# Last stage of a two-layer kernel: inverse sums on ScalarE, 32-row maxima, later weight waits, first normalisations in a pipeline

## The chip, the cores and the metric

The kernel runs on one core of a Trainium2 chip. The time is the device time of one execution in microseconds. A core has TensorE (PE, matmuls into PSUM, with weight loads shown apart as PEld), VectorE (DVE), ScalarE (ACT), GpSimd (POOL) and SyncE (SP, which issues the DMAs here). Each runs its own list of instructions in order, and they wait for each other by semaphores. TensorE runs at one of two granted clock levels, 1.2 or 2.4 GHz, which the profile gives as a share of full speed (0.50 or 1.00).

## The reference, cut to what matters

Two layers work on x, shape 4 x 512 x 128. The first (a state space mixer, then six pairs of local attention and feed-forward) is untouched. The second, in fp32:

```python
h = _layernorm(x, axis=-1) * (1 + ca) + sa
x = x + ga * _L1_attn_ref(h, ...)          # below
h = _layernorm(x, axis=-1) * (1 + cb) + sb
x = x + gb * _L1_ffn_ref(h, ...)           # shared expert + best 2 of 8 experts

# _L1_attn_ref: 8 heads of 32, keys and values through a latent of 64
q = (x @ Wq.T).reshape(b, t, N_HEADS, HEAD_DIM)
kv_latent = x @ Wkv_down.T
k = (kv_latent @ Wk_up.T).reshape(...); v = (kv_latent @ Wv_up.T).reshape(...)
scores = jnp.einsum('bqhd,bkhd->bhqk', q, k) * scale
attn = jax.nn.softmax(scores, axis=-1)
out = jnp.einsum('bhqk,bkhd->bqhd', attn, v)
return out.reshape(b, t, N_HEADS * HEAD_DIM) @ Wo.T
```

## The kernel before, in words

`build` (L2038) runs three stages one after the other: `mixer`, `local_layers` and `attention_and_experts` (L1296). Only the last changes; the two others end 2292 us into the profiled span. Data lies feature-major: 128 features on the partitions, 512 tokens of one batch row b (0 to 3) along the free axis.

At its start the last stage loads twelve weight tensors (L1450). TensorE, ScalarE and VectorE each begin with a wait for all of them. Then `start(step, slot)` runs a prologue: `slot(j)` does the layer norm of batch row j + 1 and the projection of row j. A layer norm takes a mean on TensorE (L1464, matmul with a constant matrix), a centring on VectorE (L1857), a square on ScalarE (L1706), a variance on TensorE (L1468), a logarithm and an exponential on ScalarE (L1710, L1714: the reciprocal root), a product on GpSimd (L1815) and four operations on VectorE (L1861 to L1872: one Newton step, then scale and shift). All four rows pass through one PSUM bank, so the mean of the next row waits until the variance of the last has been read. `project` (L1475 to L1487) makes the latent, queries, keys and values.

Attention goes in 8 groups n (a batch row and four of its heads), each with 4 key tiles kt. A step k = 4n + kt, from 0 to 31, does on TensorE:
- `key_scores`: for each of the four heads the negative row maximum is put into the bank as a product with one row of ones (L1547), and the scores of 128 keys against 512 queries are added (L1551). The four heads sit in four groups of 32 rows of the array.
- `query_scores` in two pairs (L1513), five steps ahead (LEAD), only to get the row maxima, which VectorE takes from PSUM (L1896). Both pairs use the same two banks, so a pair waits for the row maximum of the pair before.
- `times_v` of the step before (L1563); in the last step of a group the transposes of the maxima for the next (L1532).
- after a group `group_sums` (L1581), from weights that VectorE and GpSimd have added up (L1910, L1832). VectorE then takes the reciprocal (L1914) and scales the group's output (L1919) in `scale_outputs`, and `times_v` of the next group waits for that.

ScalarE takes the exponential (L1743, `weigh`) in two halves. A fixed table hangs further jobs on the steps, for each batch row b from step 9 + 8b: output projection (WO, L1589), mean, variance, refinement of the second layer norm, router (L1597), then the routing on VectorE in three parts (L1940 to L1971). PIECES puts the shared expert and the eight experts of rows 0 and 1 into steps 17 and 25, and those of rows 2 and 3 at the end (L1624, L1630, L1636, L1647, L1669).

Of the kernel before, what the change touches and what calls it, by code (L numbers as in the profile page):

```python
# [11 lines left out]
ALU = mybir.AluOpType  # L12
# [1283 lines left out]
def attention_and_experts(nc, t, XR, X, mod, PS, onesm, ident, epsc, out):  # L1296

    with ExitStack() as ctx:
# [3 lines left out]
        def sem(name):  # L1302
# [41 lines left out]
        zs = sb("c_zs", [P, HQ, L])  # L1344
        rz = sb("c_rz", [P, L])
# [38 lines left out]
        z_mm = sem("z_mm")  # L1384
        ao_ready = sem("ao_ready")
# [7 lines left out]
        sh_mm = sem("sh_mm")  # L1393
# [10 lines left out]
        WEIGHTS = [(aq, "aq"), (akd, "akd"), (akv, "akv"), (awo, "awo"), (rw, "rw"), (rb, "rb"), (ridx, "ridx"),  # L1404
                   (sw13, "sw13"), (sw2, "sw2"), (ew1, "ew1"), (ew2, "ew2"), (sel2, "sel2")]
# [19 lines left out]
        def start(step, slot):  # L1425

            for j in range(-2, 2):
                slot(j)
            step(-5)
            slot(2)  # L1430
            step(-4)
            step(-3)
            slot(3)
            for k in range(-2, END):
                step(k)
# [12 lines left out]
        def _(sp):  # L1448
            for dst, name in WEIGHTS:
                sp.dma_start(dst[:], t[name]).then_inc(weights, 16)  # L1450
            for b in range(B):
                sp.wait_ge(res_ready, b + 1)
                sp.dma_start(out[:, b, :], res[:]).then_inc(stored, 16)
# [4 lines left out]
        def _(pe):  # L1458
            pe.wait_ge(weights, 16 * len(WEIGHTS))
            pe.wait_ge(zeroed, 1)  # L1460

# [4 lines left out]
            def var(q, bank):  # L1466
                pe.wait_ge(ln_sq, q + 1)
                pe.matmul(PS[:, bank, :], onesm[:], lnsq[:], start=True, stop=True).then_inc(ln_var, 1)  # L1468

            def project(b):  # L1470
                if b:
                    pe.wait_ge(prj_out, OUTS * b)
                    pe.wait_ge(q_out, 2 * b)
                pe.wait_ge(h_ready, b + 1)
                pe.matmul(PS[0:AR, 2, :], akd[:], h1T[:, b % 2, :], start=True, stop=True).then_inc(prj_mm, 1)  # L1475
# [671 lines left out]
```

## Time and profile before

| | |
|---|---|
| median of 3 runs | 2773.96 us (2765.63 to 2775.41) |
| profiled execution | 2788.37 us, its span 2786.3 us |
| PE busy | 2504.4 us (90%) |
| DVE busy | 1919.0 us (69%) |
| ACT busy | 1541.9 us (55%) |
| POOL busy | 1131.7 us (41%) |
| mean granted clock of TensorE over the span | 0.92 |

Busy time is the time in which an engine has an instruction of its own at work; the shares are of the span. An engine's idle time costs something only where the chain that ends last passes through it. The ends of matmuls are modelled, and a busy TensorE is not one at its peak. The whole of the last stage lies in the final 494 us.

### The profile page before, as it was taken

What the parts mean: (1) busy time and instruction counts of PE and PEld (TensorE: products, weight loads), DVE (VectorE), ACT (ScalarE), POOL (GpSimd) and SP (SyncE); (2) the same over time, 40 slices, a digit from 0 to 9 for tenths busy, and PEclk for the clock granted to TensorE, in tenths of its full rate; (3) what the DMA queues carried; (4) which work ended last, traced back from release to release, by engine and by line L of the source; (5) the groups of instructions that cost most, each with busy time, mean ns of one, the idle gap of its engine ahead of it and who ended that gap; (6) DMA issues with size and microseconds to landing.
All of it is one profiled execution on the core that took longest, in us unless ns stands there. A gap on an engine that the chain in (4) does not pass through costs nothing. (4 is left out here: it accounts for less than half of the span.)

```text
span 2786.3 us, 85241 instructions
## 1 busy us (share of the span) xinstructions
PE 2504.4 (90%) x33716; PEld 1396.9 (50%) x33716; DVE 1919.0 (69%) x4218; ACT 1541.9 (55%) x3722; POOL 1131.7 (41%) x1296
## 2 busy tenths in 40 slices
PE   6696686999999999999999999999999967899888
PEld 3232233666666666666666666666666622323223
DVE  3654655888877788888877888778788824444553
ACT  3233223777777776667777777777777622222233
POOL 0110114655555555555555555555555500211220
PEclk9898797999999999999999999999999977756778
DMA  1000002222322232222222232223222200000000
GB/s 59 0 0 0 0 0 78 60 51 57 76 50 57 50 83 52 58 51 69 63 56 54 63 73 49 58 55 73 54 57 54 47 20 18 1 0 4 1 4 8
DMA packets 200537, 115.94 MB, mean 42 GB/s; under 512 B 31904, under 2 KB 191392, under 8 KB 199904
## 3 DMA queue, kind: packets, MB, share of 16 engines
q1 hardware_dynamic: 200160, 110.66, 16.8%
q8 instruction: 268, 4.39, 0.7%
q14 instruction: 109, 0.89, 0.1%
HBM read 23.42 MB, written 1.05 MB: 9 GB/s over the span
## 5 line engine op out<-in xcount | busy, mean ns | idle before, releaser
L1159 POOL TENSOR_TENSOR qka<-qkc,qks 128x512 f32<-128x512 f32 x384 | 487.4, 1269 | 486.2 <-DVE qks L1212 486.2
L1166 POOL TENSOR_TENSOR qkr<-qka,rnc 128x512 f32<-128x512 f32 x384 | 412.1, 1073 | 57.5 <-POOL rnc L1163 1.0
L857 PE MATMUL PS<-wqkv,xst 128*128 128x512 f32 x768 | 395.2, 596 | 19.0 <-DMA xst<-X 17.8
L1069 ACT ACTIVATE oT<-PS 128x256 f32<-128x256 f32 x384 | 147.8, 385 | 366.1 <-PE PS L952 366.1
L1205 DVE TENSOR_TENSOR qkc<-PS,rc 128x512 f32<-128x512 f32 x384 | 263.2, 686 | 120.6 <-ACT qksq L1036 117.1
L1212 DVE TENSOR_TENSOR qks<-PS,rs 128x256 f32<-128x256 f32 x768 | 286.1, 414 | 0.0
L878 PEld LDWEIGHTS PS<-vv,pT 64*32 64x32 f32 x9216 | 128.4, 106 | 306.1 <-issue 303.1
L1218 DVE TENSOR_REDUCE ssr<-qksq 128x8 f32<-128x512 f32 x384 | 259.3, 675 | 0.0
L891 PE MATMUL PS<-ident,qkr 128*128 128x128 f32 x1536 | 252.3, 287 | 1.9 <-DVE qks L1212 1.9
L1042 ACT ACTIVATE qkT<-PS 128x512 f32<-128x512 f32 x384 | 228.0, 594 | 19.3 <-PE PS L891 18.7
L902 PE MATMUL PS<-wqkv,xst 128*128 128x256 f32 x768 | 230.3, 382 | 0.0
L1036 ACT ACTIVATE qksq<-PS 128x512 f32<-128x512 f32 x384 | 222.8, 580 | 12.9 <-PE PS L857 12.7
L945 PE MATMUL PS<-oT,wog 128*128 128x256 f32 x768 | 217.1, 405 | 1.0 <-DVE on L1190 0.6
L1085 ACT ACTIVATE pex<-smd 128x256 f32<-128x256 f32 x384 | 157.2, 409 | 85.0 <-DVE smd L1235 81.8
L878 PE MATMUL PS<-vv,pT 64*32 64x65 f32 x9216 | 189.7, 222 | 15.9 <-ACT oT L1069 13.0
L1188 DVE RECIPROCAL zinv<-PS 128x4 f32<-128x4 f32 x384 | 69.3, 180 | 184.3 <-PE PS L878 183.3
L912 PE MATMUL PS<-ident,pex 128*128 128x128 f32 x768 | 149.6, 277 | 45.3 <-ACT pex L1085 45.1
L928 PE MATMUL PS<-qkT 64*32 64x64 f32 x12288 | 190.2, 222 | 0.0
L878 PE MATMUL PS<-vrow,pT 64*32 64x65 f32 x3072 | 182.0, 223 | 0.0
L891 PEld LDWEIGHTS PS<-ident,qkr 128*128 128x128 f32 x1536 | 161.5, 141 | 39.9 <-POOL qkr L1166 3.3
L396 POOL TENSOR_TENSOR dec<-dec,tri 128x256 f32<-128x256 f32 x64 | 46.4, 725 | 329.8 <-ACT dec L375 329.4
L1190 DVE TENSOR_TENSOR on<-PS,zinv 128x256 f32<-128x256 f32 x384 | 162.9, 424 | 13.3
(254 smaller groups left out, 4840.5 us busy)
## 6 DMA issues: line engine op xcount, KB each, us to landing
vv<-vrow SPq DMA_DIRECT2D x768, 65.0 KB, 2.1
vv<-vrow SPq DMA_DIRECT2D x576, 32.5 KB, 1.9
wqkv<-in_wqkv SPq DMA_DIRECT2D x24, 384.0 KB, 3.7
xst<-X SPq DMA_DIRECT2D x192, 32.0 KB, 1.9
fx<-XA SPq DMA_DIRECT2D x48, 128.0 KB
vv<-vrow SPq DMA_DIRECT2D x192, 16.2 KB, 1.8
wog<-in_wo SPq DMA_DIRECT2D x24, 128.0 KB, 2.6
w<-in_w SPq DMA_DIRECT2D x6, 341.0 KB, 3.1
```

Of the source, the lines that this page charges most:

```text
L857: pe.matmul(PS[:, BQK[u % 2], :], xst[:, tile, :], wqkv[:, g, 0:2 * GW], start=True, stop=True).then_inc(qk_mm, 1)
L878: mm = pe.matmul(PS[WIN * j:WIN * (j + 1), BO + e, m * (QD + 1):(m + 1) * (QD + 1)], pT[r:r + QD, u % 2, m, WIN * j:WIN * (j + 1)], vals[: ...
L891: mm = pe.transpose(PS[:, BQK[(u + 1) % 2], k * P:(k + 1) * P], qkr[:, u % 2, k // 2, (k % 2) * 2:(k % 2) * 2 + 2, :] .rearrange("p h d -> ...
L902: pe.matmul(PS[:, BVP, 0:GW], xst[:, tile, :], wqkv[:, g, 2 * GW:3 * GW], start=True, stop=True).then_inc(v_mm, 1)
L945: mm = pe.matmul(PS[:, BO + 1, HALFB:HALFB + 2 * P], wog[:, g, k, :], oT[:, k, lo:lo + 2 * P], start=(k == 0), stop=(k == HP - 1))
L1036: act.activation(qksq[:].rearrange("p a h d -> p (a h d)"), PS[:, BQK[u % 2], :], ACT.Square).then_inc(sq_out, 1)
L1042: act.activation(qkT[:, :, :, WIN + tile * P:WIN + (tile + 1) * P], PS[:, BQK[(u + 1) % 2], :].rearrange("p (a m n) -> p a m n", a=2, m=HP ...
L1159: pool.tensor_tensor(qka[:, slot], qkc[:, slot], qks[:, slot], ALU.add).then_inc(add_done, 1)
L1166: pool.tensor_tensor(qkr[:, slot].rearrange("p a h d -> p (a h) d"), qka[:, slot].rearrange("p a h d -> p (a h) d"), rnc[:, slot].unsqueez ...
L1205: v.tensor_tensor(qkc[:, u % 2], PS[:, BQK[u % 2], :].rearrange("p (a h d) -> p a h d", a=2, h=GH), rc[:, u % NT].unsqueeze(2).to_broadcas ...
L1212: ins = v.tensor_tensor(qks[:, u % 2, :, :, a:a + HW], x[:, :, :, c:c + HW], rs[:, u % NT, :, a:a + HW].unsqueeze(2).to_broadcast([P, 2, G ...
L1218: v.tensor_reduce(ssr[:], qksq[:].rearrange("p a h d -> p (a h) d"), AX.X, ALU.add).then_inc(sq_sum, 1)
```

## The change

1. `inverse_sums` on ScalarE takes the place of VectorE's reciprocal: 1/s as exp(-ln s).
2. The row maxima are added by a product over 32 rows (`sel2`, of which one row is ones and 31 are zero) instead of one row of `ones`.
3. Weights come in two parts, `FIRST` (three tensors) and the rest. The waits at the head of the three engines go; the first projection waits for `FIRST`, the first key scores for the rest, the first routing too.
4. The layer norms of the attention inputs get four buffers and three PSUM banks (`BLN`), and the prologue is written out per engine: three means, then three variances, and so on.
5. In the steps VectorE's refinement of the second layer norm is cut in two (`refine` between the row maxima, `normed` behind them). `eh`, `eg` and `res` lie in memory of earlier stages, and the shared expert counts on `eh_mm`.

```diff
-        lnc = sb("c_lnc", [P, 2, L])
-        lnsq = sb("c_lnsq", [P, L])
-        lnv = sb("c_lnv", [P, L])
-        lnr = sb("c_lnr", [P, 2, L])
-        lnu = sb("c_lnu", [P, L])
+        lnc = sb("c_lnc", [P, B, L])
+        lnsq = sb("c_lnsq", [P, B - 1, L])
+        lnr = sb("c_lnr", [P, B, L])
+        lnu = sb("c_lnu", [P, 2, L])
...
-        h1T = sb("c_h1T", [P, 2, L])
+        h1T = sb("c_h1T", [P, B, L])
...
-        eh = sb("eh", [P, 2, L])
-        eg = sb("eg", [P, 2, L])
-        res = sb("res", [P, L])
+        eh, eg = XA[:, 0:2, 0:L], XA[:, 2:4, 0:L]
+        res = X[:, 0, PADX:PADX + L]
...
+        FIRST = [(akd, "akd"), (aq, "aq"), (akv, "akv")]
+        WEIGHTS = [(sel2, "sel2"), (awo, "awo"), (rw, "rw"), (rb, "rb"), (ridx, "ridx"),
+                   (sw13, "sw13"), (sw2, "sw2"), (ew1, "ew1"), (ew2, "ew2")]
...
+        BLN = (7, 0, 1, 7)
...
         def _(pe):
-            pe.wait_ge(weights, 16 * len(WEIGHTS))
-            pe.wait_ge(zeroed, 1)
...
             def project(b):
                 if b:
                     pe.wait_ge(prj_out, OUTS * b)
                     pe.wait_ge(q_out, 2 * b)
+                else:
+                    pe.wait_ge(first_in, 16 * len(FIRST))
                 pe.wait_ge(h_ready, b + 1)
...
                 if js or pair:
                     pe.wait_ge(max_ready, 2 * js + pair)
+                else:
+
+                    pe.wait_ge(ln_vr, 3 * 2 + 1)
...
             def key_scores(k):
+                if k == 0:
+                    pe.wait_ge(weights, 16 * len(WEIGHTS))
+                    pe.wait_ge(zeroed, 1)
...
-                    pe.matmul(PS[:, BST + e, :], ones[r:r + 1, :], nmT[r:r + 1, n % 2, :],
+                    pe.matmul(PS[:, BST + e, :], sel2[r:r + AD, 0, :], nmT[r:r + AD, n % 2, :],
                               start=True, stop=False, tile_position=(r, 0))
...
-            start(step, slot)
+            for q in range(3):
+                pe.wait_ge(xr_ready, q + 1)
+                mean(q, BLN[q])
+            for q in range(3):
+                var(q, BLN[q])
+            pe.wait_ge(xr_ready, 4)
+
+            pe.wait_ge(ln_vr, 1)
+            mean(3, BLN[3])
+            project(0)
+            var(3, BLN[3])
+            project(1)
+            step(-5)
+            step(-4)
+            project(2)
+            step(-3)
+            step(-2)
+            project(3)
+            for k in range(-1, END):
+                step(k)
...
         def _(act):
-            act.wait_ge(weights, 16 * len(WEIGHTS))
...
+            def inverse_sums(n):
+                act.wait_ge(z_mm, n + 1)
+                act.activation(lz[:], PS[:, BSIDE, :], ACT.Ln).then_inc(rz_ready, 1)
+                act.wait_ge(rz_ready, 2 * n + 1)
+                if n:
+                    act.wait_ge(ao_ready, n)
+                act.activation(rz[:], lz[:], ACT.Exp, scale=-1.0).then_inc(rz_ready, 1)
...
             def step(k):
+                if k >= LEAD and k % NT == 1 and k // NT - 1 < GROUPS:
+                    inverse_sums(k // NT - 1)
                 b = job(k, REFINE)
...
+            for q in range(3):
+                square(q)
+            for q in range(3):
+                rstd(q, BLN[q])
+            square(3)
+            project(0)
+            rstd(3, BLN[3])
+            for b in range(1, B):
+                project(b)
...
         def _(v):
-            v.wait_ge(weights, 16 * len(WEIGHTS))
-            v.wait_ge(zeroed, 1)
-
...
             def scale_outputs(n):
-                v.wait_ge(z_mm, n + 1)
-                v.reciprocal(rz[:], PS[:, BSIDE, :]).then_inc(ao_ready, 1)
-                v.wait_ge(ao_ready, 2 * n + 1)
+                v.wait_ge(rz_ready, 2 * n + 2)
                 v.wait_ge(pv_mm, NT * (n + 1))
...
-                b = job(k, REFINE)
-                if b is not None:
-                    if b >= 2:
-                        v.wait_ge(ey_mm, NE * (b - 1))
-                    normed(B + b, side(b), hT[:, b % 2, :], mod[:, 1, 4, b:b + 1], mod[:, 1, 3, b:b + 1])
+                fed = job(k, REFINE)
+                if fed is not None:
+                    refine(B + fed, side(fed))
                 if js < STEPS:
                     row_max(js, 1)
+                if fed is not None:
+                    if fed >= 2:
+                        v.wait_ge(ey_mm, NE * (fed - 1))
+                    normed(B + fed, hT[:, fed % 2, :], mod[:, 1, 4, fed:fed + 1], mod[:, 1, 3, fed:fed + 1])
...
-            residual(0)
-            start(step, slot)
+            for q in range(3):
+                residual(q)
+            for q in range(3):
+                centre(q, BLN[q])
+            residual(3)
+            attention_input(0)
+            centre(3, BLN[3])
+            attention_input(1)
+            queries_out(0)
+            attention_input(2)
+            queries_out(1)
+            attention_input(3)
+            step(-5)
+            step(-4)
+            queries_out(2)
+            step(-3)
+            step(-2)
+            queries_out(3)
+            for k in range(-1, END):
+                step(k)
```

## Rows read from the trace of the kernel before

**Rows 1.** Busy time by stretch: bounds and length (us), busy us per engine, clock, DMA.

```profile
2292.70:2304.03 11.33, 0.00 (x0) 0.00 (x0) 0.00 (x0) 0.01 (x1) 1.56 (x3) 0.58 0.59 178
2304.03:2319.14 15.11, 8.18 (x9) 2.01 (x9) 6.50 (x9) 3.85 (x5) 1.27 (x1) 0.50 0.00 0
2319.14:2380.32 61.18, 50.36 (x124) 18.68 (x123) 27.23 (x32) 17.61 (x29) 3.80 (x3) 0.81 0.00 0
2380.32:2447.38 67.06, 62.89 (x309) 22.18 (x309) 33.95 (x27) 18.43 (x20) 14.09 (x6) 0.68 0.00 1
2447.38:2535.57 88.19, 88.16 (x300) 26.15 (x296) 42.20 (x52) 18.52 (x22) 15.30 (x7) 0.50 0.00 1
2535.57:2548.65 13.08, 13.08 (x41) 4.32 (x38) 7.49 (x10) 3.22 (x3) 2.35 (x1) 0.50 0.00 0
2572.91:2592.57 19.66, 18.66 (x114) 5.80 (x113) 12.96 (x13) 8.14 (x10) 5.93 (x3) 1.00 0.04 14
2592.57:2631.42 38.85, 35.78 (x152) 11.75 (x149) 21.87 (x33) 8.44 (x10) 7.05 (x3) 0.60 0.00 1
2631.42:2643.42 12.00, 8.58 (x41) 3.12 (x38) 8.17 (x14) 3.22 (x3) 2.34 (x1) 0.86 0.00 0
2673.03:2717.77 44.74, 34.84 (x164) 10.63 (x164) 28.79 (x41) 13.49 (x16) 11.86 (x6) 0.66 0.00 1
```

**Rows 2.** Chain that ended last, step 10: start, length (us), what.

```profile
2460.45 2.02 PE PS L1547 x8
2462.48 1.71 PE PS L1551 x8
2464.18 1.69 PE PS L1513 x4
2465.88 1.87 PE PS L1563 x8
2467.74 2.01 PE PS L1513 x4
```

**Rows 3.** Timeline of TensorE, first key-score matmuls of steps 2 to 5, 18, 19.

```profile
2394.65 0.70 PE L1547 MATMUL PS<-c_nmT,c_ones 1*128 1x512 f32 x2
...
2399.56 0.70 PE L1547 MATMUL PS<-c_nmT,c_ones 1*128 1x512 f32 x2
...
2405.48 0.70 PE L1547 MATMUL PS<-c_nmT,c_ones 1*128 1x512 f32 x2
...
2412.42 0.71 PE L1547 MATMUL PS<-c_nmT,c_ones 1*128 1x512 f32 x4
...
2572.91 1.14 PE L1547 MATMUL PS<-c_nmT,c_ones 1*128 1x512 f32 x8
2573.88 1.04 PE L1551 MATMUL PS<-c_qT,c_kT 32*128 32x512 f32 x8
...
2579.20 1.14 PE L1547 MATMUL PS<-c_nmT,c_ones 1*128 1x512 f32 x8
```

**Rows 4.** Groups from 2304 us on: count, busy us, mean ns, idle before.

```profile
L1896 DVE TENSOR_REDUCE c_nm<-PS 128x2 f32<-128x1024 f32 x64 | 78.4, 1225 | 122.9 <-PE PS L1513 122.9
L1743 ACT ACTIVATE prob<-PS 128x1024 f32<-128x1024 f32 x64 | 62.0, 1021 | 169.4 <-PE PS L1551 169.4
L1832 POOL TENSOR_TENSOR c_zs<-c_zs,prob 128x1024 f32<-128x1024 f32 x16 | 38.4, 2398 | 136.9 <-ACT prob L1743 136.9
L1914 DVE RECIPROCAL c_rz<-PS 128x512 f32<-128x512 f32 x8 | 26.8, 3352 | 1.4 <-PE PS L1581 1.3
L1710 ACT ACTIVATE c_lnv<-PS,epsc 128x512 f32<-128x512 f32 x8 | 5.5, 687 | 21.5 <-PE PS L1468 21.5
```

**Rows 5.** Timeline of TensorE in step 21: idle before, and its releaser.

```profile
2598.60 1.94 PE L1563 MATMUL PS<-prob,c_v 128*32 128x512 f32 x8 [2.86 <-DVE aoT L1919]
```

**Rows 6.** Timeline of VectorE in the routing of batch row 2.

```profile
2700.28 2.12 DVE L1941 TENSOR_TENSOR rt<-rt,rm 128x32 f32<-128x32 f32 x1
2702.43 0.19 DVE L1942 TENSOR_TENSOR rt<-rt,ridx 128x32 f32<-128x32 f32 x1
```

More of the change, by code:

```diff
@@ L1293, in _, with attention_and_experts @@
             v.wait_ge(ff_new, PHASES)
-def attention_and_experts(nc, t, XR, X, mod, PS, onesm, ident, epsc, out):
+def attention_and_experts(nc, t, XR, X, XA, mod, PS, onesm, ident, epsc, out):
     with ExitStack() as ctx:
@@ L1423, in pieces @@
             return [(int(x[0]), x[1]) for x in PIECES.get(k, "").split()]
[L1425 to L1435, printed above, removed]
+        BLN = (7, 0, 1, 7)
         def sums(k):
@@ L1448, in _ @@
         def _(sp):
+            for dst, name in FIRST:
+                sp.dma_start(dst[:], t[name]).then_inc(first_in, 16)
             for dst, name in WEIGHTS:
@@ L1452, in _ @@
                 sp.wait_ge(res_ready, b + 1)
-                sp.dma_start(out[:, b, :], res[:]).then_inc(stored, 16)
+                sp.dma_start(out[:, b, :], res).then_inc(stored, 16)
+            sp.wait_ge(first_in, 16 * len(FIRST))
             sp.wait_ge(weights, 16 * len(WEIGHTS))
@@ L1467, in var @@
                 pe.wait_ge(ln_sq, q + 1)
-                pe.matmul(PS[:, bank, :], onesm[:], lnsq[:], start=True, stop=True).then_inc(ln_var, 1)
+                pe.matmul(PS[:, bank, :], onesm[:], lnsq[:, q % (B - 1), :], start=True, stop=True).then_inc(ln_var, 1)
             def project(b):
@@ L1647, in piece @@
                             pe.matmul(PS[:, 2 * c + m, :], sw13[:, c, m * P:(m + 1) * P], hT[:, b % 2, :],
-                                      start=True, stop=True).then_inc(sh_mm, 1)
+                                      start=True, stop=True).then_inc(eh_mm, 1)
                 if x == "B":
@@ new lines, in project @@
+            def project(b):
+                act.wait_ge(prj_mm, PRJS * b + 1)
+                if b >= 2:
+                    act.wait_ge(prj_mm, PRJS * (b - 1))
+                act.activation(lat[:, b % 2, :], PS[0:AR, 2, :], ACT.Copy).then_inc(prj_out, 1)
+                for m in range(2):
+                    act.wait_ge(prj_mm, PRJS * b + m + 4)
+                    act.activation(kT[:, b, m, :], PS[:, 5 + m, :], ACT.Copy).then_inc(prj_out, 1)
+                for m in range(2):
+                    act.wait_ge(prj_mm, PRJS * b + m + 6)
+                    act.activation(vt[:, b, 2 * m:2 * m + 2, :].rearrange("p i n -> p (i n)"), PS[:, 2 + m, :],
+                                   ACT.Copy).then_inc(prj_out, 1)
@@ L1839, in step @@
                     add_weights(k - 1)
-            start(step, slot)
+            for q in range(B):
+                scaled_centred(q)
+            for k in range(-1, END):
+                step(k)
         @block.vector
         def _(v):
-            v.wait_ge(weights, 16 * len(WEIGHTS))
-            v.wait_ge(zeroed, 1)
             def residual(b):
@@ L1926, in route @@
             def route(b):
+                if b == 0:
+                    v.wait_ge(weights, 16 * len(WEIGHTS))
+                    v.wait_ge(zeroed, 1)
                 done = [ROUTER_OPS * b]
@@ L1998, in piece @@
                         v.wait_ge(stored, 16 * b)
-                    v.scalar_tensor_tensor(res[:], PS[:, BSIDE, :], mod[:, 1, 5, b:b + 1], XR[:, b, :],
+                    v.scalar_tensor_tensor(res, PS[:, BSIDE, :], mod[:, 1, 5, b:b + 1], XR[:, b, :],
                                            ALU.mult, ALU.add).then_inc(res_ready, 1)
@@ L2032, in step @@
                     piece(b, x)
-            residual(0)
-            start(step, slot)
+            for q in range(3):
[16 more added lines that the diff above has]
+            queries_out(3)
+            for k in range(-1, END):
+                step(k)
 def build(nc, t, out):
@@ L2053, in build @@
         local_layers(nc, t, X, XA, PS, onesm, ident, epsc)
-        attention_and_experts(nc, t, XR, X, mod, PS, onesm, ident, epsc, out)
+        attention_and_experts(nc, t, XR, X, XA, mod, PS, onesm, ident, epsc, out)
 def rows(w, k=P):
```

114 lines of the change are left out of this document (39 added, 75 removed).

## The prediction

> **What bounds the kernel now.** I read three views of the last stage in this order: busy time by stretch, the chain of waits cut to one step, and the timeline of TensorE. The stretches come first [rows 1]. Nothing of the change runs before 2292.7 us, so 493.6 us of the span of 2786.3 are in play. The first stretch, 11.33 us, has no work on any engine that counts: everybody waits for all twelve weight loads. Then come 15.11 us up to the first projection and 61.18 us of projections and row maxima, and then the attention steps, 32 key tiles k = 0 to 31. Two rows are to be held against each other: 88.19 us for the eight steps 9 to 16, TensorE busy 88.16, granted clock 0.50 (1.2 GHz); and 19.66 us for the three steps 18 to 20, clock 1.00 (2.4 GHz), with the same kinds of matmul. At the low clock a step is TensorE's own time: 2.02 + 1.71 + 1.69 + 1.87 + 2.01 = 9.3 us in the chain [rows 2], and whatever else is fed comes on top. At the high clock the same matmuls take about half, and a step takes 4.9 us (2394.65 to 2399.56), 5.9 with the transposes of the maxima, 6.9 with the sums of a group, 6.3 with a mean; of the 19.66 for steps 18 to 20 that leaves 13.4, which I split by content into 7.1 with a variance and transposes and 6.3 with a refinement and sums [rows 1, 3]. What bounds it there is an alternation: one pair of score matmuls, then VectorE's row maximum of 1.23 us, twice a step [rows 4]; twice (1.1 + 0.1 + 1.23) is 4.9. So which clock the steps get is the largest term, and then the 87.6 us ahead of step 0.
>
> What TensorE did before the level changed: it stood idle 2.86 us at 2595.7, in a high stretch, waiting for the scaled outputs behind the reciprocal, and the stretch after it is at 0.60 [rows 5, 1]. The 88 us at 0.50 have no idle time at all, so work alone did not bring the level back; in them L1547 (eight instructions of one row each, 2.02 us) is 22% of each step [rows 2].
>
> **The weights.** The wait of 11.33 us goes, but for 0.1 of issue: 11.2. The first projection now waits for three small loads, issued first; in the stretch before all twelve landed within it [rows 1], and the projection comes some 12 us later than the issue. If that cover were gone it would cost under 1 us. SyncE issues twelve loads as before, none moved past another queue. All other users (router, `ones`, first key scores) come tens of us later.
>
> **The first normalisations.** Before: 15.11 us to the first projection, in which TensorE is busy 8.18 (nine instructions, two a product, so 1.8 a product at 1.2 GHz). After: three means, three variances in a row; the first projection is held by the residuals (three ahead of the first centring), two more means in TensorE's queue, then logarithm, exponential and four VectorE steps. I count 12.7 us: 2.4 less. In the 61.18 us TensorE is idle 10.8 [rows 1]. Five means and variances leave the gaps between projections, 5 x 1.1 = 5.5, and I take 3.5 of the idle as theirs: 9.0. The remaining idle belongs to the row maxima, which the change keeps, and two pairs of steps with gaps still fall between the projections, so I leave their low clock as it is. Sum 11.4; ends: 0 (VectorE now does four normalisations, two query copies and the first maxima in one queue, and the row maximum of step -5 waits behind the fourth normalisation) and 16.3 (all idle and all five products).
>
> **Inverse sums.** Removed: eight reciprocals of 3.35 us on VectorE [rows 4]. Added on ScalarE: a logarithm and an exponential of the size of L1710, 0.69 us each, and a hand-over of 0.1: 1.5 us [rows 4]. The new wait (for the group's sums) stands ahead of `weigh` of the same step in ScalarE's queue. TensorE issues the sums ahead of the key scores that `weigh` needs, which take 2.0 us at the high clock (1.1 + 1.0) and 3.7 at the low; so 1.5 hides under them, and nobody waits. Without that cover it would be 8 x 1.5 = 12. The output scaling then comes 1.5 + 0.7 us after the sums instead of 3.4 + 0.7; the matmul with V that needs it comes about 3 us after, so the idle time of 2.86 goes. What is late next is the row maximum alternation: I take 5.3 for such a step. At the low clock the reciprocal costs nothing, except in the last group, where nothing lies beside it.
>
> **Maxima with 32 rows.** The same eight instructions, 32 rows for one. Nearest row: L1551, 32 rows, 1.04 us for eight against 1.14 for L1547 [rows 3]; at the low clock 1.71 against 2.02 [rows 2]. Cost in itself 0; ends -0.1 and +0.1 a step. What it does to the clock no row shows; the ends are nothing and the whole step at 2.4 GHz.
>
> **The clock, the choice.** I take high from step 2 on: in the profile the level had come up by then after a start like the new one, and it held through steps 2 to 5 and 18 to 21, until the idle time that now goes. Steps 0 and 1 stay at 7 and 6 us.
>
> - Steps 0 to 8: 7.0 + 6.0 + 4.9 + 5.9 + 6.9 + 5.3 + 4.9 + 5.9 + 6.9 = 53.7 for 67.06: 13.4.
> - Steps 9 to 16, with output projection (two products, 1.8 each at the low clock by the count above, so 1.9 together at the high one), mean, variance, refinement, router and three parts of the routing chain. A chain part is nine or ten small VectorE operations at 0.22 us [rows 6], 2 us; with two maxima (2.5), one sum (1.2) and the wait for one pair (1.2) that makes VectorE the bound at 7.0. So 7.2 + 6.3 + 7.1 + 6.3 + 6.8 + 7.0 + 7.2 + 7.4 = 55.3 for 88.19: 32.9.
> - Step 17 up to the shared expert: 5.3 + 1.9 = 7.2 for 13.08: 5.9.
> - Steps 18 to 20: high already, 0.
> - Steps 21 to 24: 6.8 + 7.0 + 7.2 + 7.4 = 28.4 for 38.85: 10.4.
> - Step 25: 7.1 for 12.00: 4.9.
> - Step 27 to the last output projection, no more query scores: key scores 2.0, then two exponentials, 2.0 together [rows 4], and 0.2 of hand-overs, so 4.2 a step. With the variance 6.2, rstd and refinement 5.8, then 4.5 and 4.2, then 2.0 + 2.0 + 2.4 (GpSimd's sum [rows 4]) + 1.1 + 1.5 + 0.8 = 9.8 and the projection 1.9: 32.4 for 44.74 [rows 1]: 12.3.
>
> Pieces of the experts (`eh`, `eg`, `res` in other memory, one semaphore for two) and the tail behind 2717.8 change nothing: 0, at most a few us either way by the clock.
>
> Sum: 11.2 + 11.4 + 13.4 + 32.9 + 5.9 + 10.4 + 4.9 + 12.3 = 102.4. The profiled execution took 2788.4 (span 2786.3 and 2.1 around it); 2686.0 of its own kind. It lay 14.4 above the median of 2773.96, so for the median 2671.6, I say 2672. If those 14.4 were low-clock time in this very stage, the median would gain that much less: 2686, inside the range.
>
> **VectorE against GpSimd.** A tiny operation L1941 took 2.12 us where its neighbour L1942 took 0.19 [rows 6], while GpSimd summed. The Trainium skill, "SBUF — State Buffer", section "Who interferes with whom", says that a VectorE instruction with two SBUF inputs and a GpSimd instruction that reads SBUF exclude each other for the whole instruction. The trace agrees with that. The change speaks neither for nor against it by itself, but steps of 5 us in place of 9 to 11 take VectorE's slack, so it becomes a rival.
>
> **Rivals.**
> 1. The low clock returns and stays, as it did through steps 6 to 17. For it: 88 us fully busy without a rise [rows 1]. Against: the idle time before the fall goes, and the one-row matmuls too. Gain then 22.6 ahead of the steps, plus 12 in steps 21, 25, 29 and 33: 2739. 10%.
> 2. Blocks by GpSimd's sums land on VectorE's chain in the shorter steps: 24 sums in three of four steps, 1.9 us each (2.12 less 0.19), 46 us: 2718. Against: VectorE's own sum starts with GpSimd's, and the maxima read PSUM and show no such rows. 5%.
> 3. Slower. The prologue, now with its row maxima spread between the projections, hands over at the low clock and all steps stay there, those too that were high. Then steps 0 to 8 take 9 x 9.3 and 6 for transposes and sums, 90 for 67; 18 to 20 take 35 for 20; 21 to 26 some 9 more, 27 on 3: +50, less 22.6: 2801. It decides from the sixth additional low step (22.6 / 4.4). Against: the level rose at step 2 before. 4%.
> 4. The pipelined normalisations bring nothing and only the wait goes: 2683. 9%.
>
> The forecast itself has 72%, with its own range 2655 to 2695. The range 2652 to 2715 leaves out rivals 1 and 3, most of rival 2, and a little of the rest. A difference of 0.5% (14 us) is what a measurement of this kernel can tell from none. Rivals 1 and 2 and 4 are all faster by more: faster 93%; same 3% (rival 1 with rival 4's prologue, and a bad start); slower 4%.
>
> **What would show it.** In the changed profile: first VectorE work within 1 us of the stage's start; step 0 some 65 us after it (87.6 before); granted clock 0.95 or more from step 2 to 27 and steps of 4.9 to 7.4; ScalarE's pair ended before the key scores; no idle time before L1563's successor; L1547's successor at about 1.1 us for eight. Wrong would be: clock 0.50 anywhere in steps 3 to 26 for over 10 us, chain steps over 8 us, or step 0 later than 75 us.

## The result and the profile after

The changed kernel takes 2694.86 us (median of 4 runs, 2694.72 to 2700.15) against 2774.68 us (4 runs) of the kernel before in the same comparison: ratio 0.9723, 95% interval 0.9699 to 0.9748. The forecast was 2672 (2652 to 2715). Sign and range hold; the gain is 79.8 us where 102.4 were summed.

The head of the changed kernel's page, to be held against the table of before (PE 2504.4, DVE 1919.0, mean clock 0.92; now 0.952):

```profile
span 2698.4 us, 85247 instructions
PE 2424.1 (90%) x33716; PEld 1377.3 (51%) x33716; DVE 1894.4 (70%) x4210; ACT 1551.2 (57%) x3738; POOL 1133.2 (42%) x1296
PEclk9887887999999999999999999999999997799988
```

TensorE has the same 33716 matmuls and is busy 80 us less: they ran at a higher clock, they did not become fewer. The stage now begins (first weight load) at 2297.33. Busy time by stretch of the changed kernel, columns as in [rows 1]:

```profile
2297.33:2309.72 12.39, 8.21 (x15) 3.07 (x15) 9.04 (x12) 6.79 (x10) 5.07 (x6) 0.83 0.55 162
2309.72:2370.46 60.74, 51.29 (x116) 18.63 (x119) 24.77 (x30) 14.34 (x24) 2.24 (x2) 0.72 0.00 0
2370.46:2421.19 50.73, 46.79 (x308) 17.85 (x306) 30.41 (x26) 19.65 (x22) 14.07 (x6) 0.97 0.00 1
2421.19:2474.71 53.52, 48.26 (x301) 16.20 (x297) 35.64 (x51) 20.97 (x26) 15.96 (x7) 0.98 0.00 1
2474.71:2482.52 7.81, 7.47 (x40) 2.75 (x37) 4.23 (x9) 4.45 (x5) 2.34 (x1) 0.90 0.00 0
2506.01:2525.64 19.63, 18.63 (x113) 5.80 (x112) 12.98 (x13) 8.14 (x10) 5.92 (x3) 1.00 0.03 14
2525.64:2551.57 25.93, 22.00 (x152) 8.12 (x149) 18.46 (x32) 9.67 (x12) 7.69 (x3) 1.00 0.01 2
2551.57:2560.20 8.63, 8.29 (x40) 3.05 (x37) 4.86 (x13) 4.45 (x5) 2.34 (x1) 0.81 0.00 0
2589.97:2628.76 38.79, 26.79 (x164) 8.64 (x163) 24.10 (x39) 15.94 (x20) 11.45 (x6) 0.84 0.00 1
```

The fourth row is the centre of the case: steps 9 to 16 were 88.19 us at 0.50 with TensorE busy throughout; they are 53.52 us at 0.98 with 5.3 us idle.

| stretch (us) | before | forecast | after | gain forecast | gain measured |
|---|---|---|---|---|---|
| stage start to first projection | 26.44 | 12.7 | 12.39 | 13.6 (11.2 + 2.4) | 14.05 |
| first projection to step 0 | 61.18 | 52.2 | 60.74 | 9.0 | 0.44 |
| steps 0 to 8 | 67.06 | 53.7 | 50.73 | 13.4 | 16.33 |
| steps 9 to 16 | 88.19 | 55.3 | 53.52 | 32.9 | 34.67 |
| step 17 to the shared expert | 13.08 | 7.2 | 7.81 | 5.9 | 5.27 |
| steps 18 to 20 | 19.66 | 19.66 | 19.63 | 0 | 0.03 |
| steps 21 to 24 | 38.85 | 28.4 | 25.93 | 10.4 | 12.92 |
| step 25 to the shared expert | 12.00 | 7.1 | 8.63 | 4.9 | 3.37 |
| step 27 to the last output projection | 44.74 | 32.4 | 38.79 | 12.3 | 5.95 |
| the rest (experts, tail) | 122.4 | 122.4 | 122.9 | 0 | -0.5 |
| whole stage | 493.6 | 391.2 | 401.1 | 102.4 | 92.5 |

The stage starts 4.6 us later than before (2297.33 against 2292.74), in stages that did not change. The profiled executions took 2788.37 and 2700.15, 88.2 apart; the first lay 13.7 above its median and the second 5.3 above, so 8.4 more go and 79.8 stay.

Groups of the changed kernel from 2304 us on, columns as in [rows 4]:

```profile
L1909 DVE TENSOR_REDUCE c_nm<-PS 128x2 f32<-128x1024 f32 x64 | 78.4, 1225 | 78.7 <-PE PS L1499 78.7
L1745 ACT ACTIVATE prob<-PS 128x1024 f32<-128x1024 f32 x64 | 62.0, 1021 | 84.9 <-PE PS L1541 84.9
L1850 POOL TENSOR_TENSOR c_zs<-c_zs,prob 128x1024 f32<-128x1024 f32 x16 | 39.4, 2462 | 88.1 <-ACT prob L1745 88.1
L1754 ACT ACTIVATE c_rz<-c_lz 128x512 f32<-128x512 f32 x8 | 5.0, 630 | 0.2
L1750 ACT ACTIVATE c_lz<-PS 128x512 f32<-128x512 f32 x8 | 4.8, 597 | 27.7 <-PE PS L1571 27.7
```

The inverse sums are 0.60 + 0.63 = 1.23 us in place of 3.35, and the row maxima and exponentials keep their durations. VectorE's wait for score matmuls (L1499, L1513 before) fell from 122.9 to 78.7 us.

The timeline of TensorE in the changed kernel: the query projections and one pair of row maxima in the prologue, the wait in step 16, and the first part of step 21, which is the place of [rows 5]:

```profile
2311.59 3.78 PE L1472 MATMUL PS<-c_h1T,aq 128*128 128x512 f32 x4
...
2321.25 1.98 PE L1472 MATMUL PS<-c_h1T,aq 128*128 128x512 f32 x4
...
2332.55 2.07 PE L1499 MATMUL PS<-c_kT,c_qT 32*128 32x512 f32 x4 [1.41 <-DVE c_nm L1909]
...
2339.84 3.62 PE L1472 MATMUL PS<-c_h1T,aq 128*128 128x512 f32 x4
...
2359.81 3.78 PE L1472 MATMUL PS<-c_h1T,aq 128*128 128x512 f32 x4
...
2471.79 1.13 PE L1499 MATMUL PS<-c_kT,c_qT 32*128 32x512 f32 x4 [1.85 <-DVE c_nm L1909]
...
2525.64 1.14 PE L1537 MATMUL PS<-c_nmT,sel 32*128 32x512 f32 x8
2526.61 1.04 PE L1541 MATMUL PS<-c_qT,c_kT 32*128 32x512 f32 x8
2527.47 1.02 PE L1499 MATMUL PS<-c_kT,c_qT 32*128 32x512 f32 x4
2528.42 1.06 PE L1553 MATMUL PS<-prob,c_v 128*32 128x512 f32 x8
```

In step 21 `times_v` (L1553) follows the scores without a gap where 2.86 us stood, and the 32-row product takes 1.14 us for eight, as the one-row product did [rows 3]; at the low level the latter took 2.02 [rows 2]. In the prologue only the second of the four query projections (L1472) runs at the high level, in 1.98 us. The first takes 3.78, behind 2.35 us of idle time. The third and fourth take 3.62 and 3.78, each behind the row maxima of two steps, with 1.3 to 1.4 us of idle time ahead of all pairs of matmuls but the first.

### The profile page after: what moved, and what is told of

It is laid out like the page before. It is cut to its first block and busy times, and to the rows that moved or that the text cites. A ratio compares the mean times of both kernels' runs of the same rounds, so it can differ in the third digit from the quotient of the medians.

```text
span 2698.4 us, 85247 instructions
## 1 busy us (share of the span) xinstructions
PE 2424.1 (90%) x33716; PEld 1377.3 (51%) x33716; DVE 1894.4 (70%) x4210; ACT 1551.2 (57%) x3738; POOL 1133.2 (42%) x1296
## 3 DMA queue, kind: packets, MB, share of 16 engines
HBM read 23.42 MB, written 1.05 MB: 9 GB/s over the span
## 5 line engine op out<-in xcount | busy, mean ns | idle before, releaser
L1163 POOL TENSOR_SCALAR rnc<-rn 128x8 f32<-128x8 f32 x384 | 75.7, 197 | 236.4 <-ACT rn L1081 235.7
```

## The experiments

Each group of kernels ran on one chip beside the kernel before, whose median was 2771.0 to 2774.7 us in all of them. "The changed kernel" is the one above, 2694.9; it ran in a group of its own. The 95% intervals of the ratios are wide (7 to 13 us to either side), because the runs of the kernel before spread from 2759 to 2788 us. Where two changed kernels are called different below, the times of their four runs do not overlap either.

### One row in place of 32

```diff
-                    pe.matmul(PS[:, BST + e, :], sel2[r:r + AD, 0, :], nmT[r:r + AD, n % 2, :],
+                    pe.matmul(PS[:, BST + e, :], ones[r:r + 1, :], nmT[r:r + 1, n % 2, :],
```

> The changed kernel with the maxima added by one row of ones again; inverse sums stay on ScalarE. Theory A (both the idle time behind the reciprocal and the one-row matmuls keep the clock low): the level falls at a few places, as it does in the changed kernel near steps 16 and 24, and then stays low until the experts of steps 17 and 25, and the rise near step 0 comes some steps later: 10 to 35 us slower than the changed kernel, 2705 to 2730. Theory B (only the idle time matters): the same as the changed kernel within 5 us, 2690 to 2700. Theory C (only the rows matter): low clock nearly throughout steps 0 to 16, 50 us or more slower, 2745 or more.

Measured: 2713.45 us (2708.45 to 2714.15), ratio 0.9786 (0.9755 to 0.9817): 18.6 above the changed kernel, as theory A had it. Busy time by stretch of this kernel, steps 9 to 16 and of them 14 to 16, and the timeline of TensorE where the level falls:

```profile
2418.46:2479.23 60.77, 59.08 (x300) 18.48 (x296) 35.73 (x51) 20.97 (x26) 15.32 (x7) 0.78 0.00 1
2451.48:2479.23 27.75, 27.73 (x109) 7.92 (x108) 14.81 (x30) 6.50 (x8) 4.90 (x3) 0.52 0.00 1
```

```profile
2449.43 1.13 PE L1499 MATMUL PS<-c_kT,c_qT 32*128 32x512 f32 x4 [0.33 <-DVE c_nm L1909]
2450.49 1.06 PE L1587 MATMUL PS<-rw,c_hT 128*128 128x8 f32 x8
2451.48 1.14 PE L1537 MATMUL PS<-c_nmT,c_ones 1*128 1x512 f32 x8
2452.44 1.65 PE L1541 MATMUL PS<-c_qT,c_kT 32*128 32x512 f32 x8
```

The level falls at 2452.4, behind the router's matmuls (eight columns wide, L1587) and the one-row product, and the longest idle time of TensorE in the two steps before is 0.33 us. The changed kernel has the same sequence with the same 0.33 us at the same step and stays at 1.00. So the level is not a matter of idle time alone: what the matmuls are counts, with their durations equal. In the profiles this kernel loses its time in steps 0 and 1 (3.5 us), 14 to 17 (13.1) and 24 and 25 (5.5), all of it where the granted clock is lower.

### 16 rows in place of 32

```diff
-                    pe.matmul(PS[:, BST + e, :], sel2[r:r + AD, 0, :], nmT[r:r + AD, n % 2, :],
+                    pe.matmul(PS[:, BST + e, :], sel2[r:r + 16, 0, :], nmT[r:r + 16, n % 2, :],
```

> The changed kernel, but the row maxima are added by products over 16 rows of each group of 32 instead of 32; the output is the same. Theory A (the level follows how many rows of the array the matmuls of a step use, not only how long TensorE is busy): 16 rows lie between 1 (2713, low at steps 14 to 17 and 24) and 32 (2695), so 2696 to 2710, with at most one of the low places of the one-row kernel left. Theory D (only the idle time in front counts, and the rows of this product do not): 2713 again, since the one-row kernel has the same idle times. Theory T (any product of more than a few rows is as good): 2693 to 2697 and the level of the changed kernel.

Measured: 2704.1 us (2702.37 to 2705.25), 0.9755 (0.9725 to 0.9785), between 2713.5 for one row and 2694.9 for 32. Stretches: steps 0 and 1, 9 to 16, and 17:

```profile
2368.48:2382.75 14.27, 12.95 (x59) 6.58 (x59) 4.91 (x4) 3.88 (x4) 0.00 (x0) 0.52 0.00 0
2422.43:2475.70 53.27, 48.02 (x301) 16.14 (x297) 35.46 (x50) 20.98 (x26) 15.96 (x7) 0.99 0.00 1
2475.70:2511.80 36.10, 36.08 (x105) 13.22 (x101) 11.88 (x22) 13.48 (x18) 2.35 (x1) 0.83 0.00 0
```

With 16 rows the level holds through steps 9 to 16, where it was lost with one row. At the start it comes up a step later than with 32 (step 1 takes 7.26 us against 4.48, as late as with one row, 7.03), and it is lower in step 17 (36.10 against 31.30). Theories D and T miss and A holds: how many rows there are matters, not only whether there is more than one. Each of these is one profile, and two profiles of one and the same kernel further down differ by 1.3 us in step 17; the differences read here are larger.

### The reciprocal back on VectorE

```diff
-                v.wait_ge(rz_ready, 2 * n + 2)
+                v.wait_ge(z_mm, n + 1)
+                v.reciprocal(rz[:], PS[:, BSIDE, :]).then_inc(rz_ready, 1)
+                v.wait_ge(rz_ready, n + 1)
...
-                if k >= LEAD and k % NT == 1 and k // NT - 1 < GROUPS:
-                    inverse_sums(k // NT - 1)
```

> The changed kernel with VectorE's reciprocal again; the maxima stay a product over 32 rows. Theory A: TensorE idles 2 to 3 us in each of steps 5, 9, 13, 17, 21, 25 and the level falls after it, but comes back within one step: 8 x 2 us of idle time and 8 x 2 us of low clock, 20 to 35 us slower than the changed kernel, 2715 to 2730. Theory B: the level falls at the first idle time and stays: 50 us or more, 2745 or more. Theory C: only the idle time itself, under 18 us, 2695 to 2713, clock 1.00 in nearly all steps.

Measured: 2716.57 us, 0.9801 (0.9771 to 0.9831), 21.7 above the changed kernel, as theory A had it. Its steps 9 to 16:

```profile
2419.91:2484.87 64.96, 55.66 (x300) 18.81 (x296) 42.07 (x53) 18.52 (x22) 15.97 (x7) 0.85 0.00 1
```

Here the idle times are back (1.64 us before L1553 in step 5) and the level falls after them in steps 6, 9 and 13, but with 32 rows it is back within a step or two each time. Of the 11.4 us more than the changed kernel in these steps, 7.4 are TensorE's busy time at the lower clock (55.66 less 48.26), the rest idle time.

### Both undone, prologue kept

```diff
-                    pe.matmul(PS[:, BST + e, :], sel2[r:r + AD, 0, :], nmT[r:r + AD, n % 2, :],
+                    pe.matmul(PS[:, BST + e, :], ones[r:r + 1, :], nmT[r:r + 1, n % 2, :],
...
-                v.wait_ge(rz_ready, 2 * n + 2)
+                v.wait_ge(z_mm, n + 1)
+                v.reciprocal(rz[:], PS[:, BSIDE, :]).then_inc(rz_ready, 1)
+                v.wait_ge(rz_ready, n + 1)
...
-                    inverse_sums(k // NT - 1)
```

> The changed kernel with reciprocal and one-row maxima, so that only prologue, weight waits and the split refinement are left of the change. All theories: low clock at steps 6 to 16 and 21 to 24 as in the kernel before, so the gain is the prologue's 12 to 16 us: 2758 to 2765. Should it be below 2740, the prologue or the split refinement itself had freed the clock.

Measured: 2744.57 us, 0.9905 (0.9875 to 0.9936): a gain of 29.5 against before, where every theory had 2758 to 2765. The expectation missed by 13 us or more. Steps 9 to 16, and steps 7 to 12:

```profile
2424.49:2492.47 67.98, 62.26 (x301) 20.06 (x297) 42.16 (x53) 18.52 (x22) 15.34 (x7) 0.76 0.00 1
2411.84:2452.63 40.79, 37.50 (x229) 12.74 (x227) 27.84 (x24) 14.44 (x17) 12.98 (x6) 1.00 0.00 1
```

The level fell at step 6 and was back at step 7, with one-row products, where in the profile of before the same steps had stayed low up to 17. So one row does not forbid the rise, and part of before's 88 us at 0.50 is not due to its matmuls alone. Steps 13 to 16 are low again, as before. What is left of the change is the prologue with its weight waits and, from step 12 on, the split refinement, which comes too late to bring the level up at step 7. The profile of before is also a run with more low clock than most: its mean granted clock is 0.920, that of the runs near the median 0.929 or 0.930, and no trace shows where those were low. Of the 29.5 us some 14 are the way to step 0 (73.3 us after the stage's start against 87.6); what brought the other 15 is open.

### The 32-row product alone, on the kernel before

```diff
-                    pe.matmul(PS[:, BST + e, :], ones[r:r + 1, :], nmT[r:r + 1, n % 2, :],
+                    pe.matmul(PS[:, BST + e, :], sel2[r:r + AD, 0, :], nmT[r:r + AD, n % 2, :],
```

> The kernel before with the 32-row product alone. Theory A: the low stretches of 88 us and 30 us break up, a fall after each reciprocal lasts a step; gain 79.8 less the prologue's 14.5 less 20 to 35, so 2730 to 2745. Theory B: no change, 2770 to 2780. Theory C: gain 50 to 65, 2710 to 2725.

Measured: 2740.34 us, 0.9887 (0.9856 to 0.9917). An edit that removes no instruction, and shortens none at the same clock, gives 33.7 us, as theory A had it (2730 to 2745). Steps 9 to 16:

```profile
2436.48:2498.24 61.76, 52.62 (x301) 17.97 (x297) 41.39 (x50) 18.52 (x22) 15.97 (x7) 0.92 0.00 1
```

### The inverse sums alone, on the kernel before

```diff
+            def inverse_sums(n):
+                act.wait_ge(z_mm, n + 1)
+                act.activation(lz[:], PS[:, BSIDE, :], ACT.Ln).then_inc(rz_ready, 1)
...
+                act.activation(rz[:], lz[:], ACT.Exp, scale=-1.0).then_inc(rz_ready, 1)
...
-                v.reciprocal(rz[:], PS[:, BSIDE, :]).then_inc(ao_ready, 1)
```

> The kernel before with the inverse sums on ScalarE alone (one-row maxima, old prologue). Theory A, from the changed kernel with one row (2713.5) and the prologue's 14.5: 2722 to 2732, low clock only at steps 14 to 17 and 24, 25. Theory C (only the rows matter for the clock): 2765 or more.

Measured: 2725.82 us, 0.983 (0.9785 to 0.9876), 45.2 below before and in theory A's range. Steps 9 to 16:

```profile
2438.05:2498.21 60.16, 58.25 (x300) 18.53 (x297) 35.05 (x48) 21.00 (x26) 15.32 (x7) 0.80 0.00 1
```

The two edits alone bring 33.7 and 45.2, and together, on top of the new prologue, 2744.6 - 2694.9 = 49.7. They do not add: each by itself ends most of the same low stretch. (The two sums have different starts, the old prologue and the new one; both edits on the old prologue were not run.) What is left low here (steps 14 to 16) is what the one-row kernel has low.

### The waits back at the head

```diff
+            pe.wait_ge(weights, 16 * len(WEIGHTS))
+            pe.wait_ge(first_in, 16 * len(FIRST))
+            pe.wait_ge(zeroed, 1)
```

and the same at the head of ScalarE and VectorE.

> The changed kernel with all three engines waiting for all twelve weight loads at the head again; the pipelined normalisations stay. Theory W (the 14.5 us ahead of step 0 are the wait, and the pipeline brought about 3): 10 to 13 us slower than the changed kernel, 2705 to 2708. Theory P (the pipeline brought most, the wait would have been hidden behind it): under 5 us slower.

Measured: 2706.19 us (2705.44 to 2708.41), 0.9764 (0.9719 to 0.9809), 11.3 above the changed kernel. Waits of this kernel (for what, us in total, times, longest):

```profile
DVE XR L1872 <- DMA ew<-in_ew: 11.0, 1, 11.0
```

The wait alone is worth 11.3, the 11.2 of the forecast and theory W; step 0 comes 83.7 us after the stage's start against 73.1. Against the 87.6 of before the pipelined normalisations are worth 3 to 4 us, not 11.4. The five other kernels with the prologue of the changed one and no wait at the head reach step 0 after 70.6 to 73.3 us, so such a figure from one profile is good to about 2.5 us.

### VectorE takes the row maximum ahead of its sum

```diff
-                if 0 <= k - 1 < STEPS:
-                    add_weights(k - 1)
                 if js < STEPS:
                     row_max(js, 0)
+                if 0 <= k - 1 < STEPS:
+                    add_weights(k - 1)
```

> The changed kernel with VectorE's order turned round in each step: first row maximum, then its sum of weights. Theory S (order alone counts): the routing steps take 5.7 in place of 7.0, idle time of TensorE at steps 16 and 24 goes, 8 to 12 us faster, 2683 to 2687. Theory L (VectorE's sum now starts after GpSimd's and is blocked by it for its length, as rival 2 and the page on SBUF have it): VectorE's sum takes 2.5 to 3.6 us in place of 1.2 in most steps, 15 to 40 us slower, 2710 to 2735.

Measured: 2704.31 us (2703.48 to 2705.56), 0.9755 (0.971 to 0.98): 9.4 slower, and neither number. Theory L has the mechanism, not its size. VectorE's sums, and in the routing steps a small operation (L1960), now fall beside GpSimd's sums and take longer (the sums 1538 ns in the mean over 16 against 1220, 5.1 us in all; L1960 2272 over 3 against 870). The row maximum or the refinement behind them comes late, and TensorE waits for it. Timelines of VectorE and TensorE in steps 4 and 15:

```profile
2382.75 2.66 DVE L1923 TENSOR_TENSOR c_zs<-c_zs,prob 128x1024 f32<-128x1024 f32 x1
...
2386.69 1.13 PE L1499 MATMUL PS<-c_kT,c_qT 32*128 32x512 f32 x4 [0.96 <-DVE c_nm L1909]
...
2463.13 2.22 DVE L1960 SCALAR_TENSOR_TENSOR rt<-rt 128x32 f32<-128x32 f32 x1
...
2466.67 1.14 PE L1499 MATMUL PS<-c_kT,c_qT 32*128 32x512 f32 x2 [3.14 <-DVE c_nm L1909]
```

In the changed kernel these two waits of TensorE are 0.33 and 1.42 us. Steps 8, 12, 15, 20 and 23 become 1.3 to 1.8 us longer, and behind such waits the level falls (step 4: 10.01 us at 0.76 against 6.94 at 1.00; step 13: 7.92 at 0.78 against 6.22).

### Projections first, row maxima on two bank pairs

In the prologue the four projections run in a row and the maxima of steps 0 to 3 behind them, on two pairs of PSUM banks:

```diff
+        def max_bank(js, pair):
+            return 4 if js < NT and pair else BMAX
...
-            step(-5)
-            step(-4)
             project(2)
-            step(-3)
-            step(-2)
             project(3)
-            for k in range(-1, END):
+            for k in range(-5, END):
```

> The changed kernel with another prologue: all four projections one after the other, then the maxima of the first four steps, whose pairs take turns between two pairs of banks, so that TensorE does not wait for each row maximum. Two pairs of steps with maxima at the low clock (11.2 and 10.9 us, and a low start of the projection behind each) become eight maxima of 1.3 us in a row: step 0 comes 12 to 18 us earlier, 2677 to 2684. Rival: the level falls in the row of maxima as well, and a pair then takes 1.7 to 2.1: 5 to 10 us earlier, 2685 to 2690. Rival: VectorE becomes late with the third and fourth normalisation and nothing is won.

Measured: 2686.46 us (2681.60 to 2688.36), 0.9685 (0.9639 to 0.973), 8.4 below the changed kernel, in the range of the first rival (2685 to 2690) and not of the expectation (2677 to 2684). TensorE's timeline:

```profile
2333.61 1.98 PE L1476 MATMUL PS<-c_h1T,aq 128*128 128x512 f32 x4
...
2339.16 1.88 PE L1507 MATMUL PS<-c_kT,c_qT 32*128 32x512 f32 x8
...
2347.68 3.12 PE L1507 MATMUL PS<-c_kT,c_qT 32*128 32x512 f32 x8 [0.32 <-DVE c_nm L1913]
```

The last three projections all run at the high level; the level still falls in the row of maxima. Two pairs with 32 rows run beside each other (3.12 us for both at the low level against 2 x 2.07). Step 0 comes 61.8 us after the stage's start. The same kernel once more, in a later group on one chip with the next one and the one with 16 rows:

> The kernel with both edits (projections first, row maxima of steps 0 to 3 on two bank pairs) once more, beside the two others on one chip: 2683 to 2689.

Measured: 2684.27 us (2682.61 to 2684.81), 0.9683 (0.9654 to 0.9713).

### The order alone, one bank pair

The kernel above, with its row maxima on one pair of banks again:

```diff
-            return 4 if js < NT and pair else BMAX
+            return BMAX
...
-                    pe.wait_ge(max_ready, 2 * js + pair - 1)
+                    pe.wait_ge(max_ready, 2 * js + pair)
...
+                    pe.wait_ge(max_ready, 1)
```

> The changed kernel with the four projections first and then the row maxima of steps 0 to 3 in a row, but all pairs through one PSUM bank pair, as in the changed kernel. It tells the order from the second bank pair in the kernel that did both (2686.5, 8.4 below the changed one). If the order alone brings it: 2684 to 2689 and step 0 about 62 us after the stage's start. If the second bank pair brings it, by letting a pair of score matmuls run beside a row maximum: eight pairs each wait for a maximum, a pair takes 1.1 to 2.1 more, 8 to 12 us more than with two bank pairs: 2693 to 2699, step 0 at 70 us or later, and most of the gain gone.

Measured: 2696.79 us (2694.26 to 2699.39), 0.9728 (0.9697 to 0.9758): nothing against the changed kernel. Its timeline shows where what the projections gain is given back:

```profile
2338.16 1.13 PE L1508 MATMUL PS<-c_kT,c_qT 32*128 32x512 f32 x4
...
2346.56 2.07 PE L1508 MATMUL PS<-c_kT,c_qT 32*128 32x512 f32 x4 [1.32 <-DVE c_nm L1914]
```

From the first pair to step 0 it takes 30.3 us against 17.7 with two bank pairs. Beside the repeated kernel, on the same chip, it is 12.5 us slower. In this order the gain is the second pair of banks, which lets matmuls run beside a row maximum.

### The second part of the last routing one step later

The kernel with two bank pairs, with one more edit:

```diff
                         if part == 0:
                             routes[b] = route(b)
+                        if k == STEPS - 1:
+                            continue
                         next(routes[b])
+                        if k == STEPS:
+                            next(routes[b])
```

> The kernel with the projections first and the row maxima of steps 0 to 3 on two bank pairs (2686.5 and 2684.3 before), with one more edit: the second part of the routing of batch row 2 (L1958 among it, 2.01 us where its neighbour took 0.19, beside a sum of GpSimd's) moves from step 31 to step 32, behind VectorE's last sum of weights. Theory B (in the last group GpSimd's sum holds VectorE up, and the group sums of TensorE wait for it, 3.40 us idle in the changed kernel): the small routing operations no longer lie beside GpSimd's last sum, VectorE's last sum starts within 0.2 us of its second half of weights, the idle time before the last group sums falls by about 1.8 us to that set by GpSimd's own sum of 2.4 us, and the scaled outputs come no later: 1.5 to 2.5 us less in the profile, too little for the median to tell (2682 to 2687). Rival (VectorE was only in time with GpSimd, whose sum ends at the same moment, so nothing on TensorE moves): idle again 3.2 or more. Rival (the routing, now two parts behind the last sum, holds up the scaled outputs): the last output projection 1 us later or more.

The reason is in the last group of the changed kernel (rows of its timeline):

```profile
2616.71 2.40 POOL L1850 TENSOR_TENSOR c_zs<-c_zs,prob 128x1024 f32<-128x1024 f32 x1 [1.66 <-ACT prob L1745]
...
2617.15 2.01 DVE L1958 TENSOR_TENSOR rt<-rt,rm 128x32 f32<-128x32 f32 x1
...
2619.87 1.23 DVE L1923 TENSOR_TENSOR c_zs<-c_zs,prob 128x1024 f32<-128x1024 f32 x1
...
2621.15 1.93 PE L1571 MATMUL PS<-c_zs,c_ones 128*32 128x512 f32 x8 [3.40 <-DVE c_zs L1923]
```

A routing operation of 0.19 us takes 2.01 and ends when GpSimd's sum ends; VectorE's sum comes behind it, and TensorE waits 3.40 us. Measured with the edit: 2681.5 us (2680.1 to 2684.92), 0.9665 (0.9641 to 0.9689), the fastest of all. Its timeline at the same place:

```profile
2597.58 3.18 POOL L1854 TENSOR_TENSOR c_zs<-c_zs,prob 128x1024 f32<-128x1024 f32 x1 [1.65 <-ACT prob L1749]
...
2600.86 1.94 PE L1579 MATMUL PS<-c_zs,c_ones 128*32 128x512 f32 x8 [2.24 <-issue]
```

The idle time falls from 3.79 (in the repeated kernel above) to 2.24, and from the start of step 30 to that of the last output projection it is 15.45 us against 17.01: 1.56 less, at the low end of what theory B gave. Both rivals miss. A small routing operation still lies beside GpSimd's last sum, but behind VectorE's sum, and GpSimd's own sum now takes longer (3.18 us for 2.35). The median moved 2.8 us, which its intervals do not tell from nothing.

## Why the prediction was right, and where it was off

The total hides misses of both signs. The steps 0 to 16 and 21 to 24 gained 7.2 us more than was summed, the other stretches together 17.1 less, so the stage came out 9.9 us short.

**The weights: right.** 11.2 forecast, 11.3 when put back. The first projection came 12.39 us after the first load's issue (12.7 forecast), and no wait for the three small loads shows.

**The first normalisations: mis-sized, the largest miss.** 11.4 forecast, some 3 measured (step 0 at 73.1 us after the start against 65: 8 us). The work went as forecast: means and variances of 0.85 + 1.07 + 1.05 + 1.13 + 1.49 in the chain of before, less 1.06 that stays, are 4.5 us, and 1.4 of idle time went with them. But the step said "I leave their low clock as it is", and that is what failed. The stretch has clock 0.72 where it had 0.81 [rows 1], and that gave 5.5 of the 5.9 us back. Before, the four query projections (L1477) took 2.24, 1.91, 2.18 and 3.35 us, so three of them ran wholly or mostly at the high level. The first and the last in the chain of before, and TensorE's wait ahead of the first projection in the timeline of the changed kernel:

```profile
2321.10 2.24 PE PS L1477 x4
...
2363.24 3.35 PE PS L1477 x4
```

```profile
2309.72 1.94 PE L1470 MATMUL PS<-c_h1T,akd 128*64 128x512 f32 x2 [2.35 <-DVE c_h1T L1892]
```

Now the first, third and fourth take 3.78, 3.62 and 3.78 us. The third and fourth start low, because only maxima steps, two in a row, stand ahead of each. The first starts low behind the 2.35 us that TensorE waits for the first normalisation, and that whole projection takes 9.47 us against 7.77. All four together lost 3.5 us, and most of the rest went into the pairs of row maxima at the low level. Rival 4 ("the pipelined normalisations bring nothing") was nearer for this term, though its total of 2683 was not reached. The two other orders show both halves: with the maxima out of the way all projections but the first run high, and the maxima, now in one row, cost less only with a second pair of banks.

**Inverse sums: right.** 1.23 us for the 1.5 estimated; the idle time of [rows 5] is gone at all such steps (step 5 took 4.19 us, forecast 5.3). Steps 14 and 22 took 4.19 too, forecast 7.0: VectorE does its part of the routing behind its row maxima, so TensorE feels it one step later, in 15 and 16.

**32 rows: the price right, the effect larger than said.** In itself 1.14 us for eight as before. For the clock, the forecast named the idle time as what brings the level down and the one-row product only as a side remark. The high level of the steps rested in part on an edit whose effect on the clock the text had left open ("no row shows"), so the size of that term was right with some luck. The runs show that each has its share and the shares overlap: without the 32 rows 18.6 us are lost, without the inverse sums 21.7, without both 49.7, which is more than the sum of the two: in the changed kernel either edit alone holds most of the level.

**The clock in the steps: right.** High from step 1, steps 1 to 16 within 4.2 to 9.3 us, gain 51.0 for 46.3 in steps 0 to 16. Steps 16 and 24 fell short (9.33 and 8.52 us, forecast 7.4): L1499 waits 1.85 and 1.84 us in them (and 1.42 just ahead of step 16) behind VectorE's routing and sum, so VectorE is the bound in them; in step 16 some 0.8 us of low clock (0.90) come on top. By the text's own list a step over 8 us counts as wrong: these two are. Behind these waits steps 17 and 25 begin at the low level, up to their shared expert at clock 0.90 and 0.81, and so gained 0.6 and 1.5 us less than forecast.

**The last steps: mis-sized.** 12.3 forecast, 5.95 measured. The sum took every matmul at the high level. The level was down in step 29 and at the last sums and projection (1.93 and 3.78 us where 1.1 and 1.9 were put), after idle times of 2.72, 3.40 and 2.10 us. That is (1.93 - 1.1) + (3.78 - 1.9) = 2.7 of the 6.4 missing; steps 28 and 29 are 2.1 over, and the block by GpSimd is 1.6 by the last experiment.

**Rival 2: there, but small.** The blocks by GpSimd's sums are real, and the one that was tested lies on the path: 1.6 us, where the rival had 46 in all. That the others fall on operations with slack behind them was not tested. With the row maximum taken first such blocks did reach TensorE, and that kernel is 9.4 us slower. The Trainium skill, "SBUF — State Buffer", section "Who interferes with whom", says that a VectorE instruction with two SBUF inputs and a GpSimd instruction that reads SBUF exclude each other for the whole instruction; the 2.01 us that end with GpSimd's sum agree, and so does the GpSimd sum of 3.18 us that started while VectorE's sum ran (2.35 to 2.40 in the other kernels).

**The median: half right.** The text put 14.4 us between the profiled execution and the median and said that, if they were low-clock time of this stage, the median would gain less. Before's profile lay 13.7 above its median and after's 5.3 above: 8.4 of the gain in the profile are not in the medians. Low clock is what sets such runs apart: over all 28 runs of the kernel before beside the experiments, 2759 us goes with a mean granted clock of 0.935, 2774 with 0.929 and 2788 with 0.920, the clock of the profiled one. In which steps it was lost no other trace shows. The sum of the misses: 102.4 - 9.9 in the stage - 4.6 of earlier stages + 0.3 around the span - 8.4 = 79.8.

The Trainium skill, "TensorE: Matmul & The Clock Gate", section "Part 1: The HAM clock gate", says that the clock follows how busy TensorE has been of late. The low stretch of before with 88.16 us busy of 88.19, and the fall of the one-row kernel behind 0.33 us of idle time, don't follow from busy time as the profile counts it; where the two differ, the measured rows decide here.

## What to carry to other kernels

Read the granted clock of each stretch before costing anything in it: here the same matmuls cost 53.5 or 88.2 us, and 33.7 us came from an edit that changes no instruction's duration at the same clock. Try products over all the rows of their group in place of one-row and few-row ones, and take away idle times of 1.5 to 3 us that come back in every group, most of all ahead of a long chain. When dense work is taken out from between light work, look at the clock of what follows: here the projections behind the row maxima ran low. Grouping the light work brought nothing by itself (2696.8); with a second pair of banks it brought 8 to 11 us.

## What the runs showed of the hardware

- A product over 1, 16 or 32 rows takes the same 1.14 us for eight, yet the kernel takes 2713.5, 2704.1 and 2694.9 us; the steps in which the profiles differ are those with a lower granted clock.
- The level can fall with no idle time above 0.33 us in the two steps before (one-row kernel, behind eight router matmuls of 128x8), and can stay low through 88 us without idle time (clock 0.50, steps 9 to 16 of before).
- With one-row products it came back in one kernel after one step (step 7 of the one with both edits undone) and in another after twelve (the kernel before, low from step 6 into 17); what decides that is open. That it hangs on how many rows of the array are at work is the reading that fits the three row counts; no run measured it apart from this kernel.
